# A soft-routed feed-forward stage: three reorderings around its products

**Profiler page.** The page is one execution under the profiler, slowest core; times in us unless marked ns, Lnnn a source line. Parts: engine busy times, 40 slices in busy tenths (PEclk is TensorE's granted clock), DMA queues, the critical chain, the costliest instruction groups (busy, mean ns, idle before and its releaser), DMA issues.

```text
span 189.6 us, 5423 instructions
## 1 busy us (share of the span) xinstructions
PE 177.0 (93%) x2231; PEld 116.3 (61%) x2231; DVE 129.5 (68%) x342; ACT 98.3 (52%) x207; POOL 31.6 (17%) x66
## 2 busy tenths in 40 slices
PE   7999999999899899999999999999998899979993
PEld 2456764355568586577777777877767746433382
DVE  1697447887774588998889898798971124656921
ACT  3245216664544553475858585666767722301940
POOL 2160014738524100010101010100000001201000
PEclk9999999999999999999999999999999999999998
DMA  6999999485999977789936469940000000000000
GB/s 209 391 353 290 321 440 423 171 252 186 234 387 301 216 202 206 206 220 319 243 111 183 117 165 343 422 200 3 0 3 3 0 5 0 0 0 3 0 0 7
DMA packets 15289, 33.83 MB, mean 178 GB/s; under 512 B 2065, under 2 KB 8529, under 8 KB 14482
## 3 DMA queue, kind: packets, MB, share of 16 engines
q1 hardware_dynamic: 15120, 33.37, 55.7%
q10 hardware_dynamic: 144, 0.13, 0.3%
HBM read 28.64 MB, written 4.85 MB: 177 GB/s over the span
## 4 chain that ended last, share of the span: by engine, by line
PE 71%; DVE 12%; issue 7%; ACT 5%; POOL 2%; DMA 2%; POOLq 0%; DVEq 0%; ACTq 0%
PE PS L762 13%; PE PS L746 12%; PE PS L717 11%; PE PS L489 5%; PE PS L494 4%; PE PS L547 3%; PE PS L913 2%; DMA first_sb<-first_dram 2%; DVE cols L1167 2%; ACT f L1031 2%; PE PS L535 2%; DVE mx L1390 1%; POOL rstd L349 1%; ACT ctxN L1064 1%; PE PS L668 1%
## 5 line engine op out<-in xcount | busy, mean ns | idle before, releaser
L1390 DVE TENSOR_REDUCE mx<-PS 128x1 f32<-128x512 f32 (+1 forms) x104 | 62.2, 653 | 7.1 <-PE PS L717 5.2
L1031 ACT ACTIVATE f<-PS 128x512 f32<-128x512 f32 (+1 forms) x104 | 52.3, 575 | 25.9 <-PE PS L746 25.0
L762 PE MATMUL PS<-f,v_ones 128*17 128x128 f32 x784 | 27.5, 274 | 0.1
L762 PEld LDWEIGHTS PS<-f,v_ones 128*17 128x17 f32 x784 | 20.2, 97 | 5.8 <-issue 4.3
L746 PE MATMUL PS<-q_stacked,k_parts 99*128 99x128 bf16 x196 | 18.9, 219 | 1.0 <-ACT f L1031 1.0
L746 PE MATMUL PS<-q_stacked,ctxN 99*128 99x128 bf16 x196 | 19.4, 219 | 0.3 <-ACT f L1031 0.2
L454 PE MATMUL PS<-zeros 128*128 128x512 bf16 x60 | 18.0, 411 | 1.1 <-POOL ones_row L361 1.1
L717 PE MATMUL PS<-k_parts,q_stacked 96*128 96x512 bf16 (+1 forms) x52 | 18.8, 369 | 0.0
L717 PE MATMUL PS<-ctxN,q_stacked 96*128 96x512 bf16 (+1 forms) x52 | 17.8, 369 | 0.3
L746 PEld LDWEIGHTS PS<-q_stacked,ctxN 99*128 99x128 bf16 x196 | 13.7, 97 | 6.1 <-issue 2.5
L746 PEld LDWEIGHTS PS<-q_stacked,k_parts 99*128 99x128 bf16 x196 | 13.2, 97 | 6.5 <-issue 2.8
(11 more groups left out here) (301 smaller groups left out, 272.7 us busy)
## 6 DMA issues: line engine op xcount, KB each, us to landing
f<-f_dram SPq DMA_DIRECT2D x2, 2048.0 KB, 13.4
ctxT<-ctx_t_dram SPq DMA_DIRECT2D x5, 512.0 KB, 7.4
ctxN<-ctx_n_dram SPq DMA_DIRECT2D x5, 512.0 KB, 7.3
ctxT<-up_dram SPq DMA_DIRECT2D x2, 1024.0 KB, 7.8
scratch<-down_dram SPq DMA_DIRECT2D x2, 1024.0 KB, 10.1
k_rows<-k_parts SPq DMA_DIRECT2D x3, 640.0 KB, 6.2
k_parts<-k_rows SPq DMA_DIRECT2D x12, 144.0 KB
k_rows<-k_parts SPq DMA_DIRECT2D x3, 512.0 KB, 6.0
```

Source lines behind the costliest of these rows:

```text
L762: mm = pe.matmul(PS[32 * i:32 * i + 17, 6 + hp % 2, 0:128], VX[:, 4 * g + i, hp, :], Pr[:, k % PROB_SLOTS, i * 128:i * 128 + 128], start=( ...
L1031: ac.activation(Pr[:, k % PROB_SLOTS, 0:w], PS[:, MAX_BANKS + k % ST_BANKS, 0:w], ACT.Exp).then_inc(ready("probs"), 1)
L1390: ve.tensor_reduce(mx1[:, b, n:n + 1], PS[:, k % MAX_BANKS, 0:w], X, ALU.max).then_inc(ready("part_max"), 1)
```

**Old kernel.**

- median of three runs: 191.26 us (191.06 to 193.2)
- profiled execution: 191.63 us, span 189.6 us
- busy share of the span: TensorE, VectorE, ScalarE, GpSimd: 93%, 68%, 52%, 17%
- the feed-forward, from `x` of the self-attention (45.64 us) to its own `x` (60.56 us): 14.9 us
- TensorE busy in 50 to 53 us, in 53 to 57.3 us, in 57.3 to 61 us: 2.84, 3.63, 3.66 us
- the narrow bias unit on TensorE (L472, 96 matmuls): 0.91 us of the chain, from 55.23 us
- two clock-keeping matmuls ahead of the third normalisation's transpose (L454): 0.59 us from 46.66 us; the transpose starts at 47.68 us
- first bias unit's remainder on VectorE (L1115): 0.68 us from 51.22 us
- four group copies on VectorE (L1317): 0.83 us from 51.82 us
- granted clock of TensorE in each stretch from 0 to 186 us: 1.00
- granted clock in 186 to 189.6 us, TensorE 0.53 us busy: 0.86

**Computes.**

```python
def L0_ffn(x, controller, f1, bias, f2):      # 2 groups of 32 tokens, 32 experts x 4 sets, expert size 32
    logits = einsum("bgtd,des->bgtes", grouped, controller) + tie
    perm = (logits == max(logits, axis=-3))   # which token of the group each (expert, set) takes
    dispatched = einsum("bgtd,bgtes->bgesd", grouped, perm)
    inner = relu(einsum("bgesd,desf->bgesf", dispatched, f1) + bias)
    intermediate = einsum("bgesf,esfd->bgesd", inner, f2)
    return einsum("bgesd,bgtes->bgtd", intermediate, perm)

x = x + L0_attn(layernorm(x))
x = x + L0_ffn(layernorm(x))
x = x + L1_xattn(layernorm(x), ctx)           # scores get a relative bias rel_bias[bucket(key - query)]
...
```

**Change tried.** In the slot table the third (narrow) bias unit moves from slot c5, behind the turning of the raw products, to a new slot b8, ahead of the transpose of the third normalisation, where it takes the place of two clock-keeping matmuls on TensorE. It gets a PSUM bank of its own (2) and a semaphore of its own, since TensorE now issues it ahead of the second bias unit; on ScalarE and VectorE it stays behind the second one. On ScalarE its fill now stands between those of c1 and c2, ahead of the `raw1` copy. On VectorE the `raw0` copy moves ahead of the first bias unit's remainder (b7), and the group copies (`c_pg`) move from ahead of `raw0` to behind the spreading of the inner products; their transposes on TensorE move behind the products with f2. One value unit moves from c6, ahead of the last product, to c7, behind it. The lags of the middle parts are set anew, and the two single clock-keeping matmuls behind it write bank 0 instead of 2.

```diff
--- before.py
+++ after.py
@@ -68,7 +68,7 @@
 
 
 SLOTS = {"s0": "k", "s1": "k", "a0": "k", "a1": "h", "a2": "t", "a3": "kk", "b0": "v", "b1": "vk", "b2": "k", "b3": "kk", "b4": "h",
-         "b5": "tk", "b6": "k", "b7": "b", "c1": "b", "c2": "v", "c4": "v", "c5": "bv", "c6": "v", "c7": "vvv",
+         "b5": "tk", "b6": "k", "b7": "b", "c1": "b", "b8": "b", "c2": "v", "c4": "v", "c5": "v", "c7": "vvvv",
          "d0": "v", "d1": "vv", "m0": "vv", "m1": "vv", "m2": "vv", "m3": "vv", "m4": "v", "m5": "v", "n0": "vvv"}
 UNITS, SLOT_UNITS, SLOT_STEPS = [], {}, {}
 for _slot, _kinds in SLOTS.items():
@@ -85,9 +85,9 @@
 SPLIT_COLS = [(1, *CHUNKS[n]) if kind == "k" else (0, BIAS_AT[n], 512) for kind, n in UNITS if kind != "v"]
 SPLIT_OF = {u: i for i, u in enumerate(u for u, (kind, _) in enumerate(UNITS) if kind != "v")}
 
-OWN_BANK = UNITS.index(("b", 0))
-TURNS = [u for u in range(len(UNITS)) if u != OWN_BANK]
-BANK = {u: 4 + i % 3 for i, u in enumerate(TURNS)} | {OWN_BANK: 3}
+OWN_BANK = {UNITS.index(("b", 0)): 3, UNITS.index(("b", 2)): 2}
+TURNS = [u for u in range(len(UNITS)) if u not in OWN_BANK]
+BANK = {u: 4 + i % 3 for i, u in enumerate(TURNS)} | OWN_BANK
 EARLIER = dict(zip(TURNS[3:], TURNS))
 
 KEY_PIECES = [(0, 5), (5, 9), (9, len(CHUNKS))]
@@ -471,7 +471,7 @@
                                 r = slice(NEAR_KEYS * part, NEAR_KEYS * part + NEAR_KEYS)
                                 mm = pe.matmul(PS[r, bank, q - T // 2:512:T // 2], bc("onehot", 96)[:, a:a + NEAR_KEYS],
                                                rbs[:, :], start=True, stop=True)
-                        mm.then_inc(ready("part_ps"), 1)
+                        mm.then_inc(ready("narrow_ps"), 1)
                     elif kind == "b":
                         pe.wait_ge(ready("const_in"), 32)
                         by_query = PS[:, bank, :].rearrange("p (h q) -> p q h", h=H)
@@ -508,7 +508,7 @@
             pe.matmul(PS[:, 2, 0:T], fi("wk0"), q0T[:, :], start=True, stop=True).then_inc(ready("qk0_ps"), 1)
             for half in range(2):
                 mm = pe.matmul(PS[64 * half:64 * half + 64, 3, 0:1], q0T[:, :], fi("bk0"), start=True, stop=True)
-            mm.then_inc(ready("qb0_ps"), 1)
+            mm.then_inc(ready("qk0_ps"), 1)
             pe.wait_ge(ready("qk0"), 2)
 
             for k in range(7):
@@ -618,21 +618,21 @@
             pe.matmul(PS[0:T, 1, 0:D], b_oT, we("woutT"), start=False, stop=True).then_inc(ready("dx_ps"), 1)
             fill("b6")
             fill("b7")
-            keep_clock(2, 2)
+            fill("b8")
 
 
             transpose_xn(pe, 2)
-            keep_clock(1, 2)
+            keep_clock(1, 0)
             pe.wait_ge(ready("xnT"), 3)
             pe.matmul(PS[:, 0, 0:T], we("ctrl"), xnT[:, 0, :], start=True, stop=True).then_inc(ready("lg_ps"), 1)
             fill("c1")
             pe.wait_ge(ready("permT"), 1)
             pe.transpose(PS[0:T, 1, 0:ES], c_permT, ident).then_inc(ready("perm_ps"), 1)
-            keep_clock(1, 2)
+            keep_clock(1, 0)
             pe.wait_ge(ready("perm"), 1)
             for g in range(2):
                 r = slice(g * GROUP, g * GROUP + GROUP)
-                mm = pe.matmul(PS[:, 2 - 2 * g, 0:ES], xn[r, :], c_perm[r, :], start=True, stop=True)
+                mm = pe.matmul(PS[:, g, 0:ES], xn[r, :], c_perm[r, :], start=True, stop=True)
             mm.then_inc(ready("disp_ps"), 1)
             fill("c2")
             pe.wait_ge(ready("disp"), 2)
@@ -653,12 +653,8 @@
                 mm.then_inc(ready("innerT_ps"), 1)
                 if v == 0:
                     fill("c4")
-            pe.wait_ge(ready("perm_groups"), 4)
-            for w in range(2):
-                mm = pe.transpose(PS[:, 2, w * T:w * T + T], c_pg[:, w, :], fi("ident", T)[:, 0:T])
-            mm.then_inc(ready("pm_ps"), 1)
             fill("c5")
-            pe.wait_ge(ready("part_rest"), SPLIT_OF[OWN_BANK] + 1)
+            pe.wait_ge(ready("part_rest"), SPLIT_OF[UNITS.index(("b", 0))] + 1)
             pe.wait_ge(ready("inner"), 8)
             pe.wait_ge(ready("f_in"), 32)
             for wh in range(2):
@@ -668,7 +664,11 @@
                         mm = pe.matmul(PS[32 * b4:32 * b4 + 32, 3, wh * 128:wh * 128 + 128], c_in[:, j, :],
                                        F12[:, 1, j * 128:j * 128 + 128], start=(wl == 0), stop=(wl == 3))
             mm.then_inc(ready("inter_ps"), 1)
-            fill("c6")
+            pe.wait_ge(ready("part_rest"), SPLIT_OF[UNITS.index(("b", 2))] + 1)
+            pe.wait_ge(ready("perm_groups"), 4)
+            for w in range(2):
+                mm = pe.transpose(PS[:, 2, w * T:w * T + T], c_pg[:, w, :], fi("ident", T)[:, 0:T])
+            mm.then_inc(ready("pm_ps"), 1)
             pe.wait_ge(ready("inter"), 1)
             pe.wait_ge(ready("pm"), 1)
             for w in range(2):
@@ -961,7 +961,7 @@
                     bank = BANK[u]
                     if kind == "v":
                         w = 128 * min(2, NT - 2 * n)
-                        behind = 2 if slot[0] == "b" or slot == "c2" else int(slot == "c4")
+                        behind = {"c2": 3, "c4": 2, "c5": 1}.get(slot, 2 if slot[0] == "b" else 0)
                         middle_parts(sum(x in SPLIT_OF for x in range(SLOT_UNITS[slot][0])) - behind)
                         ac.wait_ge(ready("v_ps"), n + 1)
                         ac.activation(VX[:, 2 * n:2 * n + w // 128, :, 0:16].rearrange("p t h d -> p (t h) d"),
@@ -969,7 +969,10 @@
                     else:
                         i = SPLIT_OF[u]
                         middle_parts(i - 2 if slot == "b3" else i - 1)
-                        ac.wait_ge(ready("part_ps"), i + 1)
+                        if UNITS[u] == ("b", 2):
+                            ac.wait_ge(ready("narrow_ps"), 1)
+                        else:
+                            ac.wait_ge(ready("part_ps"), i + 1)
                         ac.activation(part_dst(i, 0), as_part(PS[0:lanes(i, 0), bank, 0:SPLIT_COLS[i][2]], i), ACT.Copy).then_inc(ready("part_high"), 1)
 
 
@@ -1007,11 +1010,12 @@
             fill("b7")
 
 
-            for n in range(1, 3):
-                fill(f"c{n}")
+            fill("c1")
+            fill("b8")
+            fill("c2")
             ac.wait_ge(ready("inner_ps"), 2)
             ac.activation(c_raw[:, 512:1024], PS[:, 1, :], ACT.Copy).then_inc(ready("raw1"), 1)
-            for n in range(4, 8):
+            for n in (4, 5, 7):
                 fill(f"c{n}")
 
 
@@ -1156,7 +1160,7 @@
             bias_parts(2)
             ve.wait_ge(ready("qk0_ps"), 1)
             ve.tensor_copy(qk0[:, :], PS[:, 2, 0:T]).then_inc(ready("qk0"), 1)
-            ve.wait_ge(ready("qb0_ps"), 1)
+            ve.wait_ge(ready("qk0_ps"), 2)
             ve.tensor_copy(col[:, 0:1], PS[:, 3, 0:1]).then_inc(ready("qk0"), 1)
             for n in range(2):
                 fill(f"s{n}")
@@ -1307,17 +1311,10 @@
             fill("b6")
             ve.wait_ge(ready("disp_ps"), 1)
             for g in range(2):
-                ve.tensor_copy(c_dispT[:, :, g], PS[:, 2 - 2 * g, 0:ES]).then_inc(ready("disp"), 1)
-            fill("b7")
-            ve.wait_ge(ready("c_zeros"), 2)
-            ve.wait_ge(ready("perm"), 1)
-            for g in range(2):
-                r = slice(g * GROUP, g * GROUP + GROUP)
-                for w in range(2):
-                    ve.tensor_copy(c_pg[r, w, :].rearrange("p (b l e g) -> p g b l e", b=4, l=4, g=2)[:, g],
-                                   c_perm[r, w * 64:w * 64 + 64].rearrange("p (l b e) -> p b l e", l=4, b=4)).then_inc(ready("perm_groups"), 1)
+                ve.tensor_copy(c_dispT[:, :, g], PS[:, g, 0:ES]).then_inc(ready("disp"), 1)
             ve.wait_ge(ready("inner_ps"), 1)
             ve.tensor_copy(c_raw[:, 0:512], PS[:, 0, :]).then_inc(ready("raw0"), 1)
+            fill("b7")
             for v in range(2):
                 if v == 1:
                     fill("c1")
@@ -1332,11 +1329,18 @@
                 ve.scalar_tensor_tensor(out=c_in.rearrange("p (w l b) c -> p w l b c", w=2, l=4)[:, w_, wl, :, 8 * wl:8 * wl + 8],
                                         in0=c_tmp.rearrange("p (w l b) c -> p w l b c", w=2, l=4)[:, w_, wl], scalar=0.0,
                                         in1=bcast(co("emask"), 4), op0=ALU.max, op1=ALU.mult).then_inc(ready("inner"), 1)
+            ve.wait_ge(ready("c_zeros"), 2)
+            ve.wait_ge(ready("perm"), 1)
+            for g in range(2):
+                r = slice(g * GROUP, g * GROUP + GROUP)
+                for w in range(2):
+                    ve.tensor_copy(c_pg[r, w, :].rearrange("p (b l e g) -> p g b l e", b=4, l=4, g=2)[:, g],
+                                   c_perm[r, w * 64:w * 64 + 64].rearrange("p (l b e) -> p b l e", l=4, b=4)).then_inc(ready("perm_groups"), 1)
+            fill("b8")
+            ve.wait_ge(ready("inter_ps"), 1)
+            ve.tensor_copy(c_y, PS[:, 3, 0:256]).then_inc(ready("inter"), 1)
```

(3 more changed lines are left out.)

**After the run.** New time over old: 1.0108, so slower.

The changed kernel takes 193.67 us, the median of 19 runs (192.69 to 197.7), against 191.38 us before (190.76 to 194.12, also 19 runs); the ratio is 1.0108, 95% interval 1.0083 to 1.0133. So it is about 2.1 us slower, and the forecast of 191.6 us, at most 192.5, missed. The ratios in this text are formed from the faster executions of both kernels alone, those within 1.5% of the fastest, and can differ by some 0.3% from the quotient of the medians.

A forecast was written before the change was run, and what follows sets the result against it. A chain across engines (raw copy, turning, spreading, f2 products), not a busy engine, sets the time. The second turning's 1.07 us delay, less 0.56 and 0.3 absorbed, plus about 0.1, gave +0.3 to +0.4 us: 191.6 us, range 190.7 to 192.5.

The forecast's parts named there:

- The narrow unit ahead of the normalisation costs nothing on TensorE: On TensorE, the narrow unit's 0.91 us fit between 46.66 us and the transpose at 47.68 us, so cost nothing there.
- The first raw copy starts 0.35 us earlier: Put first, the copy can start when half the inner products is done, at 52.32 us instead of 52.68, saving 0.35 us.
- The second raw copy waits for the late remainder, a middle part, a high part and a value copy, and ends near 55.55 us: On ScalarE, these steps make the second raw copy start at about 54.95 us instead of 53.35 and end at 55.55.
- Of that delay, 0.56 us of idle time ahead of the f2 products and 0.3 us before it are absorbed: Of the second turning's 1.07 us delay, TensorE's 0.56 us idle and 0.3 us after the spreading's end absorb part.
- So the f2 products begin only 0.26 us later: On TensorE, after the absorbed waits, the products with f2 start near 57.6 us instead of 57.34.
- the turning's delay: On TensorE, the second turning starts at 55.6 us instead of 54.53, 1.07 us later, behind the late second raw copy.
- Behind the products about 0.1 us more: Behind the f2 products, group transposes and their copy take about 0.1 us more than the value unit that stood there.
- A fallen clock would be the way to a clearly slower kernel, and about 195 us: New TensorE gaps of 1.4 and 0.8 us lower the clock, doubling a 3.7 us stage; slower by over 2%: chance 0.03.

**Why the prediction was wrong.**

The forecast was 191.6 us, 0.3 to 0.4 us above before, with a range up to 192.5; measured were 193.67 us against 191.38 us, ratio 1.0108. The main cause is a chain of two waits between the inner products and the products with f2. The copy of the second half of the inner products out of PSUM (the second raw copy, on ScalarE) was held up by the first bias unit's remainder, which VectorE now made later; so the second turning on TensorE ended 1.42 us later. And VectorE's spreading of the inner products then ran into the low part of the second bias unit on GpSimd, where one instruction of 0.18 us took 0.99 us. With the narrow unit's copy moved behind the second raw copy and the second bias unit's middle part made one value unit later, and the rest of the change kept, the kernel took 191.72 us, against 191.57 for the kernel before beside it; the ratio is 0.9988 with an interval from 0.9954 to 1.0023.

Point by point:

- **The narrow unit ahead of the normalisation costs nothing on TensorE.** Right. From the start of the self-attention's last product to the first inner product it took 6.19 us both before and after.
- **The first raw copy starts 0.35 us earlier.** Right in direction, too large: it starts 7.32 us after that point (52.54 - 45.22) against 7.51 us (52.68 - 45.17), 0.19 us earlier. The first half of the inner products took 1.06 us of the chain, not half of 1.92. It gained nothing, because the copy that set the end was the second one.
- **The second raw copy waits for the late remainder, a middle part, a high part and a value copy, and ends near 55.55 us.** Right in mechanism and nearly in size: the chain shows exactly these steps, and the copy ends at 55.74 us. When the remainder alone was put back ahead of the first raw copy, the second one came 1.55 us earlier (8.37 against 9.92 us into the chain) and the kernel took 192.14 us, 0.6 us above the kernel before beside it, where the changed kernel, on another chip, was 2.0 us above it.
- **Of that delay, 0.56 us of idle time ahead of the f2 products and 0.3 us before it are absorbed.** Nearly right: the pause between the end of the spreading and the f2 products fell from 0.88 to 0.10 us.
- **So the f2 products begin only 0.26 us later.** This is the step that failed. They began 1.22 us later in the chain (13.39 against 12.17 us). The sum put nothing for the spreading itself, which keeps the 1.13 us of the trace of before only if its instructions always take the same time. It took 1.71 us: the spreading began 1.47 us later (56.80 against 55.33 us), and the second bias unit's low part on GpSimd 0.78 us earlier (56.59 against 57.37 us), since its middle part on ScalarE had moved, so that one lay on the other. With that middle part one value unit later, and nothing else changed, the eight instructions took 0.91 us and the kernel 192.61 us, 1.1 us less than the changed one on the same chip. The terms of the forecast give 0.21 us (1.07 - 0.56 - 0.3), so they were short by 1.01 us: 0.58 us by the spreading (1.71 - 1.13), 0.35 us by the turning's delay (1.07 us forecast, 1.42 us at its end), and 0.08 us by the pause, of which 0.78 us and not 0.86 were absorbed. The forecast had said nothing of GpSimd, although the trace of before held the sign: one of the eight spreading instructions took 417 ns there, the others 174 to 175, and it ended with GpSimd's low part at 55.7 us.
- **Behind the products about 0.1 us more.** Close: 0.19 us from the end of the f2 products to the new `x` (1.45 against 1.26 us).
- **A fallen clock would be the way to a clearly slower kernel, and about 195 us.** It does happen, and it is not the usual case. In one recorded execution of the changed kernel the granted clock went to 0.50 behind two idle stretches of TensorE of 1.39 and 1.72 us (forecast were 1.4 and 0.8), the f2 products took 3.60 instead of 1.99 us, and the whole 195.88 us, of which another 1.2 us are a late start. In a second one, behind gaps of the same size, it stayed at 1.00. Seven of the 19 executions had a mean granted clock of 0.971 to 0.991 and took 194.54 to 197.7 us; the other twelve had 0.997 or more and a median of 193.44 us, still above the forecast's range. With matmuls on zeros put into both gaps the median stayed (193.61 against 193.72 us), and the clock stayed at 0.997 or more in all ten executions, where without them it had fallen in three of ten.

What stays open: the waits make 1.44 us up to the new `x` in the recordings at full clock, while the 19 runs give about 2.1 us, 1.6 at the lower end of the interval. The fallen clock is part of the difference: between executions with a mean clock of 0.997 or more, on one chip, the changed kernel is 1.74 us above the kernel before (193.17 against 191.43). But the clock also falls without the change, in 7 of 31 executions of the kernel before, and where it falls there was not recorded. The remaining 0.3 us has no cause shown; the kernel with both waits repaired is as much above the kernel before at that clock (191.72 against 191.41), which is not clear of noise. It was not tried either what made TensorE pause 0.56 us ahead of the f2 products before the change; that the pause is absent in every variant with the 96 small matmuls moved away from there is an observation, not a cause shown.

**What to carry to other kernels.**

When work moves past a step whose fill is strictly ordered, follow the order through every engine: a unit that is taken in ahead of a critical copy brings along everything that must be finished before it, here a remainder that VectorE had just been told to make later. A duration from the old trace holds only while its neighbours keep their places; for VectorE instructions, look at what GpSimd will be doing at that time, and look for a maximum far above the median in the old trace as a warning. And undo suspected causes together as well as singly: here taking away only the wait on ScalarE made the collision with GpSimd longer (2.28 us of spreading instead of 1.71), and each single repair won back only a part of the loss.

**What was not expected of the hardware.**

- A VectorE instruction can sit under a GpSimd instruction until that one ends. The spreading instruction reads two arrays from SBUF; it took 992 ns in the changed kernel, 1140 and 1143 ns in two variants in which GpSimd's low part began while the spreading ran, and 603 ns in one where less of the low part was left, against a median of 178 to 183 ns in the same groups. The Trainium skill, page "SBUF — State Buffer", section "Who interferes with whom", says that a VectorE instruction with two SBUF inputs contends with a GpSimd instruction that reads SBUF, and calls the shared ports an exclusive lock. The ends agree: 57.79 us for the blocked instruction and 57.74 us for the low part. The bias units' remainders on VectorE, whose first input is in PSUM, took 680 to 687 ns whether or not a low part ran beside them.
- A plain copy from SBUF to SBUF of 32 x 64 elements did the same: 1180 ns and 1125 ns under a low part, and 407 ns for one before the change, where GpSimd's work ended at 52.17 us. Medians of the groups were 179 to 188 ns.
- TensorE idled 1.73 us at a stretch and kept a granted clock of 1.00 in one execution, and fell to 0.50 behind a gap of 1.72 us in another of the same kernel. The length of the gap alone did not decide it.
